# Routed experts: TensorE loads each expert number where it is first needed

**Profiler page.** The page is one execution under the profiler, slowest core; times in us unless marked ns, Lnnn a source line. Parts: engine busy times, 40 slices in busy tenths (PEclk is TensorE's granted clock), DMA queues, the critical chain, the costliest instruction groups (busy, mean ns, idle before and its releaser), DMA issues. The chain is left out here.

```text
span 2214.0 us, 39606 instructions
## 1 busy us (share of the span) xinstructions
PE 2020.0 (91%) x10172; PEld 1298.6 (59%) x10173; DVE 1191.1 (54%) x3444; ACT 918.2 (41%) x2097; POOL 711.8 (32%) x828
## 2 busy tenths in 40 slices
PE   6999999999898589999999798999999999868986
PEld 4555777777554244555555455567777775456765
DVE  5552333333476478778776454333333336748885
ACT  1112333333364256666665311133333336545553
POOL 4777333333501211111110077753333330011110
PEclk9999999999999689999999899999999999979998
DMA  9523333333253333333330352333333335400000
GB/s 317 195 106 127 104 104 106 103 105 105 99 165 111 114 115 116 116 116 116 112 96 27 144 157 103 110 125 103 103 107 103 103 100 163 151 1 10 20 20 29
DMA packets 122859, 239.32 MB, mean 108 GB/s; under 512 B 21526, under 2 KB 88470, under 8 KB 120342
## 3 DMA queue, kind: packets, MB, share of 16 engines
q1 hardware_dynamic: 94102, 159.70, 23.9%
q0 software_dynamic: 27648, 77.89, 9.4%
q10 hardware_dynamic: 992, 0.27, 0.1%
HBM read 127.95 MB, written 109.45 MB: 107 GB/s over the span
## 5 line engine op out<-in xcount | busy, mean ns | idle before, releaser
L774 POOL DMA_INDIRECT choices_out<-work x288 | 275.6, 957 | 464.4 <-DVE work L729 454.9
L659 PE MATMUL bank<-w,work 128*128 x1152 | 391.5, 462 | 0.0
L676 PE MATMUL bank<-w,work 88*128 x1152 | 296.0, 379 | 0.0
L1306 DVE TENSOR_REDUCE work<-bank 128x1 f32<-128x384 f32 (+3 forms) x352 | 220.8, 638 | 112.9 <-PE bank L1048 112.2
L1219 ACT ACTIVATE work<-bank 128x512 f32<-128x512 f32 (+1 forms) x352 | 192.9, 555 | 162.0 <-PE bank L1080 158.9
L659 PEld LDWEIGHTS bank<-w,work 128*128 128x128 f32 x1152 | 195.8, 190 | 65.2 <-issue 0.2
L693 ACT ACTIVATE work<-bank 128x256 f32<-128x256 f32 x288 | 110.6, 384 | 240.7 <-PE bank L642 221.9
L343 PE MATMUL bank<-work,w 128*128 128x512 f32 x440 | 206.7, 621 | 1.5 <-ACT work L408 0.8
L676 PEld LDWEIGHTS bank<-w,work 88*128 88x128 f32 x1152 | 195.6, 190 | 15.8
L358 PE MATMUL bank<-ws,work 128*128 128x256 f32 (+1 forms) x768 | 197.0, 403 | 6.2 <-DVE work L606 6.2
L725 DVE TENSOR_TENSOR work<-work,bank 128x176 f32<-128x176 f32 x288 | 97.2, 338 | 186.4 <-ACT work L702 185.0
(11 more groups left out here) (238 smaller groups left out, 3259.5 us busy)
## 6 DMA issues: line engine op xcount, KB each, us to landing
work<-slots_in SPq DMA_DIRECT2D x288, 136.0 KB, 2.2
work<-choices_out SPq DMA_DIRECT2D x64, 512.0 KB, 4.3
pieces<-work SPq DMA_DIRECT2D x96, 256.0 KB, 3.9
w<-pieces SPq DMA_DIRECT2D x64, 384.0 KB
w<-in_w SPq DMA_DIRECT2D x2, 5632.0 KB
w<-in_w SPq DMA_DIRECT2D x2, 2816.0 KB
choices_out<-work POOLq DMA_INDIRECT x288
X<-in_L_attn_x SPq DMA_DIRECT2D x8, 512.0 KB, 9.6
```

What stands on the lines that cost most here:

```text
L659: m = t.matmul(bank[2 + r % 2][:, 0:2 * I], xT[:, r % 2, k * P:(k + 1) * P], w13[:, k, bass.ds(expert[r] * (2 * I), 2 * I)], start=(k == 0 ...
L676: m = t.matmul(bank[6 + h][:, 0:E], hT[:, h, c * P:(c + 1) * P], w2[0:HK, c, bass.ds(expert[r - 2] * E, E)], start=(c == 0), stop=(c == 1))
L774: g.indirect_dma_start(YT[:, :], bass.IndirectOffsetOnAxis(yidx[:, (r - 2) % UNROLL:(r - 2) % UNROLL + 1], 0), ys[:, q, :], None).then_inc ...
L1306: v.tensor_reduce(nmx[:, n, hs[0]:hs[0] + len(hs)], max_bank(m, r)[:, 0:len(hs) * w].rearrange("p (h k) -> p h k", k=w), AX_X, ALU.max, ne ...
```

**Old kernel.**

- median of 3 runs: 2212.47 us (2210.55 to 2217.9)
- the profiled execution's own time: 2215.87 us
- its span: 2214.0 us
- mean granted TensorE clock: 0.961 of full speed
- TensorE matmuls busy: 2020.0 us, 91% of the span
- VectorE, ScalarE, GpSimd busy: 1191.1, 918.2, 711.8 us
- first routed stage: from 212.7 us to about 585 us of the span
- second routed stage: from 1455.5 us to about 1825 us

**Reference program.**

```python
def _L0_ffn_ref(hidden_states, gate_w, sgate_w, w13, w2, shared_gate_up_w, shared_down_w):
    x = hidden_states.reshape(-1, H)                 # 4096 tokens, H = 256
    shared = _silu_and_mul(x @ shared_gate_up_w.T) @ shared_down_w.T
    shared = shared * jax.nn.sigmoid(x @ sgate_w.T)
    routing_weights = jax.nn.softmax((x @ gate_w.T).astype(jnp.float32), axis=-1)
    topk_w, topk_ids = jax.lax.top_k(routing_weights, 4)      # 4 of 16 experts
    def body(acc, ew):
        w13_e, w2_e, e = ew                          # (352, 256), (256, 176)
        coef = jnp.sum(jnp.where(topk_ids == e, topk_w, 0.0), axis=-1)
        h = _silu_and_mul(x @ w13_e.T)
        acc = acc + (h @ w2_e.T).astype(jnp.float32) * coef[:, None]
        return (acc, None)
    ...
x = x + 0.5 * _L0_ffn_ref(_layernorm(x), ...)
x = x + _L0_attn_ref(_layernorm(x), ...)
x = x + 0.5 * _L0_ffn_ref(_layernorm(x), ...)
...
```

**Modification.** At the beginning of a round TensorE loaded up to three expert numbers at once, ahead of everything else: those of the two tiles before and that of the round's first tile. Now the first tile's number is loaded behind the transposes of the next tile, and the two older numbers are loaded in the first and the second step of the round, behind the gate and up matmuls. The load for the next tile, in the other steps, moves from behind the gate and up matmuls to behind the down matmuls. The number of loads stays the same.

```diff
             def step(n, r, has):
                 i = n * UNROLL + r
-                if r == 0:
-                    for l in (-2, -1, 0):
-                        if has(-l):
-                            expert[l] = expert_of(t, i + l)
                 if has(-1):
                     turn(n, r + 1)
                 if has(0):
+                    if r == 0:
+                        expert[0] = expert_of(t, i)
                     need(t, s["r_xT"], o + i + 1 + AHEAD)
                     need(t, s["r_hid"], o + i + 1)
                     for k in range(KT):
                         m = t.matmul(bank[2 + r % 2][:, 0:2 * I], xT[:, r % 2, k * P:(k + 1) * P],
                                      w13[:, k, bass.ds(expert[r] * (2 * I), 2 * I)], start=(k == 0), stop=(k == KT - 1))
                     m.then_inc(s["r_up"], 1)
-                    if r + 1 < UNROLL:
-                        expert[r + 1] = expert_of(t, i + 1)
+                if r < 2 and has(2):
+                    expert[r - 2] = expert_of(t, i - 2)
                 if has(1):
 ...
                         m = t.matmul(bank[6 + h][:, 0:E], hT[:, h, c * P:(c + 1) * P],
                                      w2[0:HK, c, bass.ds(expert[r - 2] * E, E)], start=(c == 0), stop=(c == 1))
                     m.then_inc(s["r_down"], 1)
+                if has(0) and r + 1 < UNROLL:
+                    expert[r + 1] = expert_of(t, i + 1)
```

**Estimate beforehand.** TensorE was taken to bound the routed stages, idle only at round starts. Full cover of 32 x 0.61 + 2 x 0.14 = 20 us, about 5 us if the jump stayed exposed; 17 us taken: 2195 us, range 2186 to 2206.

**Outcome.** Change in run time: -1.3%.

| | before | after |
|---|---|---|
| median | 2213.55 us (2210.55 to 2217.9, 4 runs) | 2187.12 us (2183.65 to 2189.28, 4 runs) |
| ratio | | 0.9873, 95% interval 0.986 to 0.9887 |
| span of the profiled execution | 2214.0 us | 2181.8 us |
| TensorE matmuls busy | 2020.0 us | 2002.1 us |
| first routed stage | 373.66 us | 360.18 us |

The change gained 26.4 us by the medians. The stages in the table run from the start of the first transpose at L642 to that of the first matmul at L303 behind the routed tiles. They are 13.48 and 13.34 us shorter, 26.8 us together, which is the gain of the medians. The two profiled executions differ by 32 us; the rest of that lies between and behind the stages, where the program is the same, and is scatter.

The account below looks back on a forecast made before the run.

Parts of the forecast that it names:

- What bounds the stages: Two routed stages: TensorE is the bottleneck, its matmuls gapless, idle only where a round of eight tiles begins; 16.2 us in 33 cases.
- One budget for jump and loads: Round starts: queued work covers loads or jump, not both; jump about 0.47 us of 0.61; without loads, jump mostly covered.
- The sum: Round boundaries of both routed stages, if all is covered: 32 x 0.61 + 2 x 0.14 = 20 us gained.
- The ceiling: Gain if jump and loads are all covered at the round boundaries: 20 us.
- may add a little more: Matmuls restarted without a gap at round boundaries might gain a little beyond the 17 us; no size given.
- The discount: Round boundaries: 17 us taken instead of 20; if the jump stays exposed, only about 5 us.
- The other loads: Next tile's load behind the down matmuls (L676) should be free; the two older numbers' loads fall in later steps with slack.
- The rival: Load behind L676 exposed 0.1 us in each of 252 tiles, 25 us against 17 gained: 2220 us; slower given 0.06.
- not negligible: Price of a load, from VectorE's cast at L722 waiting 0.59 us for issue; three should eat most of the queue's cover.

**Why the prediction had the direction right and the gain 9 us too small.**

The main cause of the gain: wherever a round of eight tiles began (a head), TensorE's sequencer ran three loads of expert numbers and the loop's branch or set-up in one piece. At a head in the loop these and the register work around them were 2.9 us of control instructions, with only 2.3 us of matmuls queued. The 34 heads cost 0.79 us each on average (0.82 us at 32 of them, 0.25 us at the two behind the loop); after the change they cost nothing, and the two routed stages are 13.5 and 13.3 us shorter, against 26.4 us by the medians. With rounds of 16 tiles the kernel before took 2199.8 us beside 2214.6 us with rounds of eight: 14.8 us less, where 18 heads less at 0.79 us each would give 14.2 us.

- **What bounds the stages.** It was said that TensorE is the bottleneck there and idles only at the heads. That held, but for the stages' starts (one of the 33 waits, 1.5 us, was there): after the change it is idle 0.84 us of 360.18 us in the first stage, and the gain went into the end undiminished.
- **One budget for jump and loads.** It was said that queued work covers the loads or the jump but not both, and that without loads at that place the jump would be covered. That was right: after the change L642 starts 0.87 us behind the down matmuls at a head, as in mid-round. The cover was even larger than was said: with one or two of the three loads put back at the head the stages were only 0.5 and 1.1 us longer. The third load was the one too many. The step's working was off, though: it put 0.47 us of the 0.61 us down to the jump, because the head behind the loop, without a jump back, was only 0.14 us late. That head runs the branch too, untaken, in 0.23 us against 0.49 us; the jump is 0.26 us of the difference, and the other 0.2 us are slower loads and register work.
- **The sum, the step that failed.** The ceiling was put at 32 x 0.61 + 2 x 0.14 = 20 us, with 0.61 us as the price of a head: the lateness of the first transpose. That is the gap alone. What follows it was left out of the sum, as something that "may add a little more", and it was a third as much again: behind a head in the loop the transposes and the gate and up matmuls ran 0.09 and 0.10 us slower than in mid-round, and over the 34 heads the tile behind the gap lost 6.7 us. A few heads were later than 0.61 us, up to 0.76 us, which is another 0.4 us.
- **The discount.** 3 us were then taken off because part of the jump might stay exposed. Nothing stayed exposed. These 3 us and the 7 us missing from the sum are the difference between the 17 us forecast and the 26.8 us that the stages gained. With the ratio 0.9873 applied to the 2212.47 us that the prediction started from, the kernel after is at 2184 us, below the low end of 2186.
- **The other loads.** It was said that the next tile's load is free behind the down matmuls: right, moved alone it gave 1.0001 of the time before. That the older numbers, loaded behind the gate and up matmuls of a round's first two tiles, fall in steps with slack was right only because of this move. With the next tile's load left behind the gate and up matmuls, back to back with an older one, the kernel took 2194.4 us, 7 us more, without a single idle interval at the heads: the sequencer's lead over the down matmuls fell from 1.62 us to 0.08 us there, and the loss is spread over slower matmuls.
- **The rival.** It was said that the next tile's load might be exposed by 0.1 us in each of 252 tiles. That did not happen; mid-round tiles take 2.49 us in both kernels.

The price of a load, which the prediction had only as "not negligible", is nearly 0.8 us of the sequencer, more than its records add up to (0.52 us). A later guess of 0.47 us, made from those records, sized two experiments wrongly: one needless load at the head cost 0.45 us a head instead of nothing, and two real ones cost 0.04 us instead of 0.34. How the lead is won back can be read from the traces. Taken from the end of a tile's first register instruction for its down matmuls to their start, the lead is 0.31, 0.75, 1.43 and then 1.62 us in the four tiles behind a head of the kernel before: with one load in each tile it wins back 0.4 to 0.7 us a tile. In the kernel after it is 1.02, 0.94 and then 1.62 us: the second of these tiles has two loads and wins nothing. With one needless load at the head it is 0.4 us or less in the first two tiles behind a head in the loop, and both are slowed without any gap. What sets the upper limit of 1.62 us stays open.

**What to carry to other kernels.**

An engine that never idles in mid-loop can still have its sequencer near its limit: look at how far the register instructions run ahead of the matmuls, and compare that lead with the jump and the loads that stand together at one place. Spread such loads so that no place has more than the lead covers, and do not let two of them meet elsewhere. When pricing a gap, take the time from one tile to the next at the gap and in mid-loop, over the whole tile, and not the idle time or the first interval alone.

**What the runs showed of the hardware.**

A load of one number into a register of TensorE's sequencer occupies it for about 0.8 us with the register work behind it (about 0.65 us where one register instruction of 46 ns less stands between two loads), though the load is recorded with 0.30 us. The jump at the end of a loop takes 0.49 us until the next load starts, and its branch is recorded with 0.21 us; not taken, it is 0.23 us and 0.08 us. TensorE's sequencer was about 2.2 us ahead of the last matmul that it had prepared. A lead that is used up shows in two ways: as an idle interval, or, when it just runs out, as matmuls 2% to 8% further apart with no idle time at all (1.21 us instead of 1.18, 0.94 instead of 0.87). Of the 13.5 us that the first stage won, 5.4 us were wider spacing of matmuls around the gaps, counted as busy.
